# Another order of work in the attention stage: projections between the units of scores, other places for maxima and attention

## What was changed

TensorE takes the fourth unit of scores behind the query projection, the fifth behind the output projection and the sixth behind the V projection; the retention scores go ahead of the transposed maxima, and the retention itself ahead of the transposes of `x2n`. VectorE takes the K remainder ahead of the fourth maximum, the fifth maximum behind `x2` and its statistics, and the first half of attention ahead of the records. No instruction is added or removed.

```diff
@@ TensorE, body
                     transposes("xnT", s1, xn[s1.par])
                 if s2:
                     scores(s2, 2)
-                if s2:
-                    scores(s2, 3)
                 if s1:
                     pe.wait_ge(S["xnT_sb"], s1.c)
...
                     columns("qT", s1, wmat["WQ"], xnT[s1.par])
                 if s2:
-                    scores(s2, 4)
+                    scores(s2, 3)
                 if s3:
                     pe.wait_ge(S["attn0"], s3.c)
                     pe.wait_ge(S["attn1"], s3.c)
                     rows("proj", s3, atT, wmat["woT"])
                 if s2:
+                    scores(s2, 4)
+                if s1:
+                    rows("v", s1, xnT[s1.par], wmat["WV"])
+                if s2:
                     scores(s2, 5)
                 if s1:
-                    rows("v", s1, xnT[s1.par], wmat["WV"])
+                    retention_scores(s1)
                 if s2:
                     maxima_transposed(s2)
                 if s1:
-                    retention_scores(s1)
                     pe.wait_ge(S["k_lo"], s1.c)
                     split_pairs("kst0", s1)
                     split_pairs("kst1", s1)
+                    retention(s1)
                 if s3:
                     pe.wait_ge(S["x2n"], s3.c)
                     transposes("x2nT", s3, x2n)
                 if s2:
                     pe.wait_ge(S["mT_sb"], s2.c)
                     shifted_scores(s2, 0)
-                if s1:
-                    retention(s1)
                 if s2:
                     shifted_scores(s2, 1)
@@ VectorE, body
                 if s2:
                     maximum(s2, 2)
+                if s1:
+                    remainder(s1, "k")
+                if s2:
                     maximum(s2, 3)
-                if s1:
-                    remainder(s1, "k")
-                if s2:
-                    maximum(s2, 4)
                 if s3:
...
                     statistics("ln3", s3, x2, st3, ag3)
                 if s2:
+                    maximum(s2, 4)
                     maximum(s2, 5)
...
                 if s1:
                     remainder(s1, "q")
+                if s2:
+                    attention(s2, 0)
                 if s3:
                     records(s3)
                 if s2:
-                    attention(s2, 0)
                     attention(s2, 1)
```

More of the change, by code:

```diff
@@ L892, in body @@
                 if s2:
-                    scores(s2, 5)
+                    scores(s2, 4)
                 if s1:
@@ L896, in body @@
                 if s2:
+                    scores(s2, 5)
+                if s1:
+                    retention_scores(s1)
+                if s2:
                     maxima_transposed(s2)
                 if s1:
-                    retention_scores(s1)
                     pe.wait_ge(S["k_lo"], s1.c)
@@ L1235, in body @@
                     maximum(s2, 2)
-                    maximum(s2, 3)
                 if s1:
@@ L1239, in body @@
                 if s2:
-                    maximum(s2, 4)
+                    maximum(s2, 3)
                 if s3:
```

## The program it belongs to

```python
# x, ctx: (8, 256, 256); pos: 256 positions
x = x + retention(layernorm(x))
x = x + cross_attention(layernorm(x), ctx)
x = x + experts(layernorm(x))

def retention(X):                       # Q, K, V = X @ W_Q, X @ W_K, X @ W_V
    return swap_last_two(((Q @ K.T) * D) @ V)       # D: decay 0.99 ** (t - s), causal

def cross_attention(X, ctx):            # 16 heads of 16, rotary positions on Q and K
    scores = where(causal, -inf, Q @ K.T / 4)
    return softmax(scores) @ V @ wo.T + wo_b

def experts(x):                         # 8 experts, the best 2 for each token
    return sum(w[e] * (silu(x @ w1[e]) * (x @ w3[e])) @ w2[e])
```

## The kernel as it stood

| what | value |
|---|---|
| time, median of 3 runs | 773.03 us (770.15 to 774.16) |
| profiled execution: its time / its span | 777.55 us / 776.0 us |
| TensorE, matmuls | busy 647.1 us (83%) |
| VectorE / ScalarE / GpSimd | busy 442.3 / 276.1 / 213.2 us |
| 171 to 215 us, one pass: TensorE / VectorE busy | 37.48 / 30.98 of 44.00 us |
| chain that ended last | TensorE 54%, VectorE 22% |
| mean granted TensorE clock | 0.920 of full speed |

### Its profile

The page is one execution under the profiler, slowest core; times in us unless marked ns, Lnnn a source line. Parts: engine busy times, 40 slices in busy tenths (PEclk is TensorE's granted clock), DMA queues, the critical chain, the costliest instruction groups (busy, mean ns, idle before and its releaser), DMA issues.

```text
span 776.0 us, 20121 instructions
## 1 busy us (share of the span) xinstructions
PE 647.1 (83%) x7712; PEld 525.7 (68%) x7713; DVE 442.3 (57%) x817; ACT 276.1 (36%) x322; POOL 213.2 (27%) x267
## 2 busy tenths in 40 slices
PE   5678889788888889787518999999999899999994
PEld 4555656555565656554317898888888798889883
DVE  6254767677685867676755454544635455653331
ACT  2334343432524343463005352434325143432220
POOL 5102224141323424143331123132222313222222
PEclk9978989989898989987758999999999999999998
DMA  8200010000101000000443343341514225121110
GB/s 284 69 0 28 2 41 30 32 24 15 39 27 41 27 14 27 14 21 22 145 148 134 83 130 89 104 113 34 177 34 136 77 64 157 20 37 27 27 31 9
DMA packets 32196, 49.18 MB, mean 63 GB/s; under 512 B 4288, under 2 KB 25664, under 8 KB 32160
## 3 DMA queue, kind: packets, MB, share of 16 engines
q1 hardware_dynamic: 20192, 31.87, 12.0%
q0 software_dynamic: 9216, 14.19, 9.0%
q10 hardware_dynamic: 2752, 2.63, 1.0%
HBM read 36.93 MB, written 12.67 MB: 64 GB/s over the span
## 4 chain that ended last, share of the span: by engine, by line
PE 54%; DVE 22%; issue 9%; DMA 4%; POOL 4%; ACT 4%; DVEq 1%; ACTq 1%; POOLq 1%; SPq 0%
PE psum L970 19%; PE psum L981 12%; PE psum L709 7%; DMA out_dram<-x,meta 3%; DVE m L1157 3%; DVE wsplit L1213 3%; PE psum L799 2%; PE psum L700 2%; DVE xn L1124 2%; PE psum L718 2%; DVE st L1110 2%; DVE rden L1164 2%; ACT wsplit L519 2%; PE psum L817 1%; POOL rs L370 1%
## 5 line engine op out<-in xcount | busy, mean ns | idle before, releaser
L970 PE MATMUL psum<-v,wsplit 128*128 128x128 f16 x2496 | 145.1, 220 | 0.4 <-issue 0.3
L970 PEld LDWEIGHTS psum<-v,wsplit 128*128 128x128 f16 x2496 | 142.6, 98 | 1.8 <-issue 0.9
L1332 DVE TENSOR_TENSOR est<-psum,est 128x1024 f32<-128x1024 f32 x39 | 47.7, 1223 | 116.0 <-PE psum L970 115.9
L439 POOL DMA_INDIRECT out_dram<-x,meta x39 | 65.9, 1689 | 126.1 <-DVE x L1373 117.4
L981 PE MATMUL psum<-wsplit,KS 128*128 128x256 f16 x624 | 72.5, 273 | 12.5 <-issue 8.2
L593 ACT ACTIVATE est<-psum 128x1024 f32<-128x1024 f32 x39 | 39.9, 1024 | 109.9 <-PE psum L970 109.9
L981 PEld LDWEIGHTS psum<-wsplit,KS 128*128 128x128 f16 x624 | 58.9, 98 | 24.9 <-issue 18.4
L970 PE MATMUL psum<-xn,wsplit 128*128 128x128 f16 x1248 | 73.5, 221 | 2.4 <-DVE est L1332 1.2
L970 PEld LDWEIGHTS psum<-xn,wsplit 128*128 128x128 f16 x1248 | 71.7, 99 | 4.7 <-issue 4.5
L1213 DVE SCALAR_TENSOR_TENSOR wsplit<-raw_w,wsplit 128x2048 f32 (+1 forms) x24 | 54.2, 2288 | 21.9 <-ACT wsplit L519 14.9
L433 POOL DMA_DIRECT2D xrec<-xs x41 | 23.7, 579 | 149.7 <-issue 146.1
(11 more groups left out here) (211 smaller groups left out, 1027.0 us busy)
## 6 DMA issues: line engine op xcount, KB each, us to landing
raw_w<-in_L_ffn_w_dram SPq DMA_DIRECT2D x24, 1024.0 KB, 5.4
xrec<-xs POOLq DMA_DIRECT2D x42, 130.0 KB, 2.4
cin<-in_ctx_dram SPq DMA_DIRECT2D x8, 256.0 KB, 2.8
xin<-in_x_dram SPq DMA_DIRECT2D x8, 256.0 KB, 3.0
out_dram<-x ACTq DMA_DIRECT2D x8, 256.0 KB, 2.3
out_dram<-x,meta POOLq DMA_INDIRECT x39, 3.8
xs<-padrec ACTq DMA_DIRECT2D x4, 130.0 KB, 2.7
xs<-padrec SPq DMA_DIRECT2D x4, 130.0 KB, 2.9
```

What stands on the lines that cost most here:

```text
L439: pool.indirect_dma_start(out=out_rows, out_offset=bass.IndirectOffsetOnAxis(ap=meta[k % UNROLL][:, 0:1].bitcast(U32), axis=0), in_=yw[k % ...
L970: last = nc.tensor.matmul(r[:, f * P:(f + 1) * P], w, rows_[:, kb, :], start=(kb == 0 and n == 0), stop=(kb == KB - 1 and n == 2))
L1332: V.tensor_tensor(h[:], ring[(2 * k + 1) % TURNS][:, :], su[:], ALU.mult).then_inc(S["h"], 1)
```

## Timing with the edit

Faster: a run takes 2.5% less time than it did.

The changed kernel takes 753.51 us (748.26 to 755.78, 4 runs) against 771.97 before: ratio 0.9754, 95% interval 0.9717 to 0.9791, so 18.5 us faster. The forecast had the direction right and the size at little more than half.

The account below looks back on a forecast made before the run. No engine is full; one VectorE-TensorE chain, with GpSimd once per batch, bounds the attention stage. Net 1.2 us for each of six full batches, about 7, plus 2 for the first pair and 1 for the clock: 763 us, 750 to 776.

Parts of the forecast that it names:

- The path: Attention stage: no engine full; one chain between VectorE and TensorE, with GpSimd once per batch, sets 42 to 45 us a batch.
- The first link: Scores, maxima and retention up to x1: VectorE without gaps and retention done earlier start x1 4.7 us earlier a batch.
- 2 us for the first two batches: First pair of batches: 2 us gained, besides about 7 us for the six full batches.
- 1 for a faster projection: Q projection behind the 2.20 us gap: gap under 1, full clock possible in some batches, 1 us gained in all.
- the wait of 1.82 us between the maxima: Fourth unit of scores waits 1.82 us for a maximum; projections between the units let VectorE run on without a gap.
- the second link: Attention 0 ahead of the records: destinations, then GpSimd's scatters, next deviation and xn come later; gives 2.8 us back.
- slow the query projection by another 0.7: Query projection behind TensorE's idling before the xn transposes: slower, another 0.7 us taken off a batch.
- TensorE was to idle nearly 3 us: Ahead of the xn transposes: TensorE idles nearly 3 us, the ground for a slower query projection.
- The way to 782 us: Strongest opposite case: later xn slows query, output and V projections, over 2 us a batch, 782 us; slower given 0.14.

## Review

### Why the prediction had the direction right and the gain too small

Four words for one batch in the attention stage: xn is its first normalisation and x1 its sum behind the retention, both on VectorE; the tail runs from the last maximum of scores to x1; the turn runs from x1 to the next batch's xn.

The kernel became 18.5 us faster (771.97 to 753.51), where 10 were forecast (773.03 to 763). **The main cause is the new place of the retention on TensorE**: its scores ahead of the transposed maxima and its product right behind the K transposes. With that alone the kernel before went from 772.26 to 748.97 us; with that alone put back, the changed kernel went from 753.51 to 779.55. It cuts the tail from 6.05 us to 3.08 alone, and to 2.74 in the whole change, in each full pass of the attention stage. The two other parts pull against each other. Taken one after the other, in this order, the medians give: the retention, 772.26 to 748.97, -23.3; on top of it the order of the units of scores and of the maxima, to 741.42, -7.6; on top of that the first half of attention ahead of the records, to 753.51, +12.1.

- **The path was read rightly.** The forecast said that no engine is full and that one chain sets the pass: VectorE's maxima, the retention, x1, and at the turn the destinations (the addresses of the routed tokens' records), GpSimd's four scatters, the next deviation and xn. From the destinations to xn it is 7.0 to 7.2 us in every turn of the changed kernel.
- **The first link, an earlier x1, was sized well, in part by luck.** Maxima without gaps and a shorter tail were to bring x1 forward by 4.7 us a batch. Measured, xn to x1 went from 18.34 to 13.98 us with attention left behind the records and the rest of the change in, so 4.36, and to 14.49 in the whole change, so 3.85. In time, six times 4.7, 2 us for the first two batches and 1 for a faster projection are 31.2; all but attention's move gained 30.8 (772.26 to 741.42). The luck: the 4.7 were read from the slowest pass, 19.47 us, where the query projection took 3.16; four of the six took 17.83 or 17.84.
- **Its emphasis was less good.** The forecast led with the wait of 1.82 us between the maxima; of its 4.7 us the maxima gave 1.7 and the tail 3.0. Measured, the tail gave 3.3, and all else 0.5 in the whole change and 1.05 with attention left behind the records. The new order of units and maxima is worth 7.6 us in all with the retention in its new place; with the retention in the old one, xn to x1 hardly moved (18.34 to 18.17).
- **The step that failed is the price of the second link**: attention's first half ahead of the records was to bring the destinations 2.8 us later in each of six passes, and to slow the query projection by another 0.7, so 3.5 six times, 21 us in all. Measured, this move cost 12.1 us (741.42 without it, 753.51 with it). That difference of 8.9 us is about the whole error of 8.5. In the trace, from x1 against the mean of 17.60 us before, the destinations start 0.9 to 1.2 us later in three turns and 2.5 in two; the turn grew by 1.35 us in the mean (24.90 to 26.25), in five turns, so 6.8 us where six times 2.8, 16.8, were charged. Against the kernel that differs in this move alone the turn grew by 1.68 us (24.57 to 26.25), 8.4 in five, and xn to x1 by 0.5 (13.98 to 14.49), 3 in six.
- **Why it was smaller:** the forecast added attention's time whole and so took the records' own as fixed. They took 3.3 us, from their first operation to the end of the destinations, and about 1.7 of that was the time for which two tiny operations, 128x2, were held: they took 1.06 and 1.01 us beside GpSimd's last mask and then its bias. Behind the first half of attention these are over, the same two take 0.16 and 0.17, and the records 1.57. For the copy a run shows the cause: with attention behind the records and GpSimd's addition of the bias moved ahead of its last two masks, the copy went from 1.01 to 0.17 and the time from 741.42 to 737.01. For the other operation it rests on the ends, which lie within 0.03 us of the mask's. The Trainium skill, "SBUF — State Buffer", section "Who interferes with whom", states that GpSimd shares a pair of ports with VectorE, that copies and tensor_scalar operations can need it, under conditions on their operands, and that one which comes second then blocks for the whole of GpSimd's instruction; the trace agrees, with the ends within 0.03 us of each other.
- **Why two turns cost more:** there the first half of the weighted values took 4.2 and 4.3 us at a granted clock of 0.64 and 0.63 in the stretch, where 2.8 us at 1.00 is the time in the others, and VectorE waited 2.13 and 2.19 us for it with the records behind it.
- **Two guesses on the clock.** TensorE was to idle nearly 3 us ahead of the xn transposes; it idled 1.12 to 1.87. A slower query projection was rightly feared: 3.16 to 3.52 us in three of six passes, against 2.92 and 3.16 in two before. The way to 782 us, where the output and V projections slow down alike, did not come: both took 1.89 in every full pass. But the projection of attention's own queries, which follows the transposes of x1's normalisation, was to run at the full clock in some batches since the gap ahead of it would shrink. The gap shrank from 2.20 to 1.11 us, and the projection still took 3.71 to 3.78 in every full pass, at a granted clock of 0.53 in one stretch around it.

In the two profiled executions, six times 3.85 less five times 1.35 is 16.4; the stretch from the first x1 to the third xn gave 1.4 and all behind the last x1 another 1.1 us, 18.9 in all. The spans differ by 21.8 us: the other 2.9 fell ahead of the first x1, in work that the change leaves as it was. The medians are 18.5 us apart, so the profiled pair shows some 3 us more than the change is worth.

### What to carry to other kernels

Before a reordering is priced, write down for the pass what stands between the last operation that the path waits for and the next: here TensorE's retention scores, the transposes of x2n and a unit of scores stood there and cost 3 us a pass, and putting them elsewhere was worth more (23.3 us) than the new order that fills a visible gap (7.6). A duration in a profile belongs to its place: an operation of 128x2 elements that takes 1 us may be held by something beside it, and then the time changes once either moves. Take the parts of a change one at a time: one of the three here cost 12 us and was hidden by the gain of the others.

### What the runs showed of the hardware that was not expected

- VectorE's smallest operations can be held to the end of a GpSimd instruction that started just before them: 1.06 and 1.01 us against 0.16 and 0.17 for the same 128x2 elements, ending within 0.03 us of GpSimd's mask (1.17 us) and bias (1.27). The reciprocal of the same size between them, 0.17 us, was not held, although it ran beside the bias.
- The query projection shows both levels of the clock with no instruction changed: 1.89 to 1.99 us at a granted clock of 1.00 (2.4 GHz), and 3.48 us in a stretch with 0.59, most of it at 1.2 GHz. In the changed kernel it was slow behind gaps of 1.71, 1.72 and 1.87 us ahead of the xn transposes and fast behind 1.12, 1.30 and none; with the retention alone put back in that kernel, slow behind 1.72, 1.73 and 1.88 and fast behind 1.29, 1.32 and none. Yet in the kernel before it was fast in four of six passes with a gap of 1.68 to 1.82 us ahead of the unit of scores before it, and with only the retention moved in all six, behind 1.49 to 1.82. The length of the gap alone does not settle it; what else does stays open.
